# Moving the root-side products of both graph convolutions out of the phase between two segment sums and into those segment sums

## What was changed

The products with W1r (the root term of the first convolution) are computed in the second segment sum and left in a new buffer `mid`; the products with W2r (the root term of the second) are computed in the third. In both, one block's work stands in every second turn of the segment sum's loops, split over the two turns, and pairs rotate through four PSUM banks where they rotated through eight. The sage phase keeps the products with W1l and W2l; DVE adds the first to `mid` and ACT applies the ReLU in place. `mid` takes room in which expert weights lay: three experts of the last layer are loaded in the second segment sum, where it was ten there and two in the third, and the other nine in the routing phase.

```diff
+KEEP = 3
...
-        def segment_sum(which, table, extra_sp, counted):
-
+        def segment_sum(which, table, extra_sp, counted, side=None):
+
+            RES = 8 if side is None else 4
             WIDE = AW if counted else D
...
+                aside = side(ctx, sem) if side is not None else None
+                TURNS = PAIRS // UN
+                assert TURNS == 2 * NB + 5
+
+                def turns(eng, turn, beside=None):
+                    turn(0)
+                    if beside is None:
+                        with eng.Fori(1, TURNS) as t:
+                            turn(t)
+                        return
+                    early, late = beside
+                    for r in range(2):
+                        turn(2 * r + 1)
+                        early(r)
+                        turn(2 * r + 2)
+                        late(r)
...
+                    for r in range(NB, NB + 2):
+                        turn(2 * r + 1)
+                        early(r)
+                        turn(2 * r + 2)
+                        late(r)
...
-                        dve.tensor_tensor(a, a, banks[b][:, 0:WIDE], ALU.add).then_inc(s_acc, 1)
+                        dve.tensor_tensor(a, a, banks[b % RES][:, 0:WIDE], ALU.add).then_inc(s_acc, 1)
...
+                    turns(dve, lambda t: turn(t, isinstance(t, int) and t == 0), aside and aside[0](dve))
...
-                                at_least(pe, s_acc, (t - 1) * UN + (b + 1))
-                                pe.matmul(banks[b][:, 0:WIDE], hot[:, b, :], G[:, ds(at[j], WIDE)],
+                                at_least(pe, s_acc, t * UN + (b + 1 - RES))
+                                pe.matmul(banks[b % RES][:, 0:WIDE], hot[:, b, :], G[:, ds(at[j], WIDE)],
...
-        SAGE_AT = (HEAD[1] - 2) * MOE[1]["PER"]
+        MID_AT = KEEP * MOE[1]["PER"]
+        SAGE_AT = MID_AT + HID // P * NB * P
+        assert SAGE_AT + 8 * HID + D <= GAP
+        mid = wbuf[:, MID_AT:SAGE_AT].rearrange("p (j n) -> p j n", j=HID // P)
         W1 = wbuf[:, SAGE_AT:SAGE_AT + 4 * HID].rearrange("p (q n) -> p q n", q=4)
         W2 = wbuf[:, SAGE_AT + 4 * HID:SAGE_AT + 4 * HID + 8 * D].rearrange("p (q n) -> p q n", q=4)
-        experts_early = load_experts(1, m2_w, 0, HEAD[1] - 2)
+        experts_early = load_experts(1, m2_w, 0, KEEP)
+        s_sage = nc.alloc_semaphore("s_sage")
 
         def load_phase7(sp, sem, relay):
-            for to, w in ((W1[:, 0:2, :], g_w1l), (W1[:, 2:4, :], g_w1r), (W2, g_w2)):
+            for to, w in ((W1[:, 2:4, :], g_w1r), (W1[:, 0:2, :], g_w1l), (W2, g_w2)):
                 sp.dma_start(to, w).then_inc(s_sage, 16)
             experts_early(sp, sem, relay)
             sp.wait_ge(s_sage, 48)
 
-        s_sage = nc.alloc_semaphore("s_sage")
-        segment_sum(1, tab[1], load_phase7, True)
+        def past(r):
+            return isinstance(r, int) and r >= NB
+
+        def root_side(ctx, sem):
+            x_in = sb(ctx, "root_x", [P, D])
+            xT = sb(ctx, "root_xT", [P, 2 * P])
+            s_in, s_tp, s_tc, s_mm, s_out = (sem(f"root_{k}") for k in ("in", "tp", "tc", "mm", "out"))
+
+            def on_dve(dve):
+                def row(r):
+                    at_least(dve, s_tp, r)
+                    dve.tensor_scalar(x_in[:, :], rows(resid, r), stats[:, ds(r, 1), 0], stats[:, ds(r, 1), 1],
+                                      ALU.subtract, ALU.mult).then_inc(s_in, 1)
+                return lambda r: row(r) if not past(r) else None, lambda r: None
+
+            def on_act(act):
+                def turned(r):
+                    act.wait_ge(s_tp, r + 1)
+                    at_least(act, s_mm, r)
+                    act.copy(xT[:, :], banks[4][:, 0:2 * P]).then_inc(s_tc, 1)
+
+                def result(r):
+                    act.wait_ge(s_mm, r + 1)
+                    act.copy(mid[:, :, ds(r * P, P)], banks[5][:, :].rearrange("p (j n) -> p j n", j=4))\
+                        .then_inc(s_out, 1)
+
+                def early(r):
+                    if not isinstance(r, int) or r > 1:
+                        result(r - 2)
+                    if not isinstance(r, int) or 1 <= r <= NB:
+                        turned(r - 1)
+                return early, lambda r: None
+
+            def on_pe(pe):
+                def turn_row(r):
+                    pe.wait_ge(s_in, r + 1)
+                    at_least(pe, s_tc, r)
+                    for k in range(2):
+                        mm = pe.transpose(banks[4][:, k * P:(k + 1) * P], x_in[:, k * P:(k + 1) * P], ident[:, :])
+                    mm.then_inc(s_tp, 1)
+
+                def root(r):
+                    pe.wait_ge(s_tc, r + 1)
+                    at_least(pe, s_out, r)
+                    for j in range(4):
+                        for k in range(2):
+                            mm = pe.matmul(banks[5][:, j * P:(j + 1) * P], W1[:, 2 + k, j * P:(j + 1) * P],
+                                           xT[:, k * P:(k + 1) * P], start=(k == 0), stop=(k == 1))
+                    mm.then_inc(s_mm, 1)
+
+                def late(r):
+                    if isinstance(r, int) and r == 0:
+                        pe.wait_ge(s_sage, 48)
+                    if not past(r):
+                        turn_row(r)
+                    if not isinstance(r, int) or 1 <= r <= NB:
+                        root(r - 1)
+                return lambda r: None, late
+
+            return on_dve, on_act, on_pe
+
+        segment_sum(1, tab[1], load_phase7, True, root_side)
...
                 def turn_rows(t):
-                    pe.wait_ge(s_in, t * 2 + 2)
+                    pe.wait_ge(s_in, t + 1)
                     at_least(pe, s_tc, t - 1)
-                    for q in range(4):
-                        mm = pe.transpose(banks[t % 2][:, q * P:(q + 1) * P],
-                                          mx[:, t % 2, q // 2, (q % 2) * P:(q % 2 + 1) * P], ident[:, :])
+                    for q in range(2):
+                        mm = pe.transpose(banks[t % 2][:, q * P:(q + 1) * P], mx[:, t % 2, q * P:(q + 1) * P],
+                                          ident[:, :])
                     mm.then_inc(s_tp, 1)
 
                 def first_layer(g, j):
                     n = len(parts[g]) * P
                     if j == 0:
                         pe.wait_ge(s_tc, parts[g][-1] + 1)
-                    at_least(pe, s_ht, (g - 1) * 4 + j + 1)
-                    for q in range(4):
+                    at_least(pe, s_sum, (g - 1) * 4 + j + 1)
+                    for q in range(2):
                         mm = pe.matmul(banks[2 + j][:, 0:n], W1[:, q, j * P:(j + 1) * P], mxT[:, g % 2, q, 0:n],
-                                       start=(q == 0), stop=(q == 3))
+                                       start=(q == 0), stop=(q == 1))
                     mm.then_inc(s_m1, 1)
 
                 def second_layer(g, t):
                     pe.wait_ge(s_ht, g * 4 + 4)
-                    at_least(pe, s_z, (t - 1) * 2)
-                    a = (t - parts[g][0]) * P
+                    at_least(pe, s_z, t - 1)
                     for q in range(4):
-                        mm = pe.matmul(banks[6 + t % 2][:, :], hT[:, q, a:a + P], W2[:, q, :],
+                        mm = pe.matmul(banks[6 + t % 2][:, 0:D], mid[:, q, t * P:(t + 1) * P], W2[:, q, 0:D],
                                        start=(q == 0), stop=(q == 3))
                     mm.then_inc(s_m2, 1)
 
                 for t in parts[0]:
                     turn_rows(t)
                 for g in range(len(parts)):
-                    first_layer(g, 0)
+                    ahead = list(parts[g + 1]) if g + 1 < len(parts) else []
+                    for j in range(4):
+                        first_layer(g, j)
+                        if ahead:
+                            turn_rows(ahead.pop(0))
                     if g > 0:
                         for t in parts[g - 1]:
                             second_layer(g - 1, t)
-                    ahead = list(parts[g + 1]) if g + 1 < len(parts) else []
-                    for j in range(1, 4):
-                        first_layer(g, j)
-                        if ahead:
-                            turn_rows(ahead.pop(0))
-                    for t in ahead:
-                        turn_rows(t)
                 for t in parts[-1]:
                     second_layer(len(parts) - 1, t)
...
                 def relu(g, j):
-                    n = len(parts[g]) * P
-                    act.wait_ge(s_m1, g * 4 + j + 1)
-                    at_least(act, s_m2, parts[g][0])
-                    act.activation(hT[:, j, 0:n], banks[2 + j][:, 0:n], ACT.Relu, bias=B1[:, j:j + 1])\
-                        .then_inc(s_ht, 1)
+                    a, e = span(g)
+                    act.wait_ge(s_sum, g * 4 + j + 1)
+                    act.activation(mid[:, j, a:e], mid[:, j, a:e], ACT.Relu, bias=B1[:, j:j + 1]).then_inc(s_ht, 1)
...
```

(149 more changed lines are left out.)

## The computation

```python
def sage_conv(x, edge_index, Wl, bl, Wr):
    src, dst = (edge_index[0], edge_index[1])
    msg = x[src]
    agg = jax.ops.segment_sum(msg, dst, num_segments=N_NODES)
    cnt = jax.ops.segment_sum(jnp.ones((edge_index.shape[1],), x.dtype), dst, num_segments=N_NODES)
    agg = agg / jnp.maximum(cnt, 1.0)[:, None]
    return agg @ Wl.T + bl + x @ Wr.T
...
h = sage_conv(x, edge_index, W1l, b1l, W1r)
h = jax.nn.relu(h)
out = sage_conv(h, edge_index, W2l, b2l, W2r)
...
x = x + _L1_gnn_ref(_layernorm(x, axis=-1), edge_index, L1_gnn_W1l, L1_gnn_b1l, L1_gnn_W1r, L1_gnn_W2l, L1_gnn_b2l, L1_gnn_W2r)
```

## The kernel as it stood

| | us |
|---|---|
| median of 3 runs | 3407.23 (3405.73 to 3408.51) |
| profiled execution, its own time | 3407.12 |
| span of the profile | 3405.3 |
| PE busy | 2386.6 (70%) |
| DVE busy | 1671.1 (49%) |
| ACT busy | 824.8 (24%) |
| POOL busy | 2064.4 (61%) |

### Profiler output for the unedited kernel

One profiled execution on the slowest core, in us unless ns is written; L12 is line 12 of the kernel. 1 busy time (PEld: TensorE's weight loads), 2 busy tenths in 40 slices (PEclk: granted clock), 3 DMA queues, 4 the chain that ended last, 5 costly groups with the idle time before them and its releaser, 6 DMA issues. The chain is left out here.

```text
span 3405.3 us, 62985 instructions
## 1 busy us (share of the span) xinstructions
PE 2386.6 (70%) x7686; PEld 1463.6 (43%) x7687; DVE 1671.1 (49%) x4726; ACT 824.8 (24%) x3018; POOL 2064.4 (61%) x2135
## 2 busy tenths in 40 slices
PE   2998666666666999980366666799566667569980
PEld 1444334333354676660233333344333334456650
DVE  8778455555562222224455555421555555543338
ACT  1444333333321222220122222211222222102220
POOL 3777677777676777776477777400677777114430
PEclk9999777777766999995577777899677776569995
DMA  1100144444212111112434444200333333122122
GB/s 55 40 2 2 57 126 129 154 129 129 77 40 82 34 33 32 33 28 78 142 117 130 129 129 129 60 19 20 103 105 117 105 117 105 61 98 63 63 67 100
DMA packets 133715, 275.93 MB, mean 81 GB/s; under 512 B 48273, under 2 KB 78587, under 8 KB 130182
## 3 DMA queue, kind: packets, MB, share of 16 engines
q0 software_dynamic: 91616, 195.37, 19.7%
q1 hardware_dynamic: 35302, 72.96, 6.0%
q10 hardware_dynamic: 6720, 6.77, 0.6%
HBM read 237.86 MB, written 37.09 MB: 81 GB/s over the span
## 5 line engine op out<-in xcount | busy, mean ns | idle before, releaser
L632 POOL DMA_INDIRECT seg_table_G<-table,wbuf x1248 | 1184.0, 949 | 656.2 <-issue 357.0
L727 PE MATMUL bank<-seg_table_G,seg_table_hot 128*128 x2640 | 1047.8, 542 | 684.5 <-DVE seg_table_hot L666 476.0
L727 PEld LDWEIGHTS bank<-seg_table_G,seg_table_hot 128*128 128x128 f32 x2640 | 593.7, 254 | 1138.8 <-issue 1064.7
L711 ACT ACTIVATE seg_table_wl<-wbuf,minus 128x1 f32 x1320 | 377.9, 294 | 844.8 <-SPq L617 616.8
L673 DVE TENSOR_TENSOR wbuf<-wbuf,bank 128x256 f32 (+1 forms) x1320 | 556.0, 421 | 20.3 <-PE bank L727 4.7
L666 DVE TENSOR_SCALAR seg_table_hot<-iota_row,seg_table_wl 128x128 f32<-128x128 f32 x880 | 260.5, 296 | 480.0 <-ACT seg_table_wl L711 474.7
L197 POOL DMA_INDIRECT records<-rec,pos_dst x416 | 404.9, 973 | 126.8 <-issue 126.8
L1101 ACT ACTIVATE ff_hT<-bank,ff_b 128x128 f32<-128x128 f32 x704 | 194.5, 377 | 642.5 <-PE bank L1060 642.5
L1068 PE MATMUL bank<-wbuf,ff_hT 128*128 x1408 | 327.2, 382 | 7.5 <-ACT ff_hT L1101 3.5
L1050 PE MATMUL bank<-wbuf,ff_xT 128*128 x704 | 328.6, 603 | 1.6 <-DVE ff_xT L1114 1.4
L356 PE MATMUL bank<-wbuf 128*128 128x416 f32 x768 | 280.5, 526 | 52.1 <-ACT wbuf L322 52.1
(11 more groups left out here) (230 smaller groups left out, 1795.3 us busy)
## 6 DMA issues: line engine op xcount, KB each, us to landing
seg_table_G<-table,wbuf POOLq DMA_INDIRECT x1248
wbuf<-in_m_w SPq DMA_DIRECT2D x8, 2048.0 KB
wbuf<-in_m_w SPq DMA_DIRECT2D x16, 1024.0 KB
slots_y<-ff_y SPq DMA_DIRECT2D x56, 128.0 KB
records<-rec,pos_dst POOLq DMA_INDIRECT x416
table<-wbuf SPq DMA_DIRECT2D x2, 3200.0 KB
tokens_x<-wbuf ACTq DMA_DIRECT2D x10, 640.0 KB
cb_Y<-tokens_y SPq DMA_DIRECT2D x5, 1280.0 KB, 6.3
```

Of the source, the lines that this page charges most:

```text
L632: pool.indirect_dma_start(G[:, a:a + D], None, table[:, :], bass.IndirectOffsetOnAxis(recs[:, t + 1, 0:1].bitcast(i32), 0))\
L711: act.activation(wl[:, b, 1:2], r[:, 2:3], ACT.Identity, bias=minus[:, ds(blk[j], 1)]).then_inc(s_wl, 1)
L727: pe.matmul(banks[b][:, 0:WIDE], hot[:, b, :], G[:, ds(at[j], WIDE)], start=True, stop=True)\
```

## Forecast, written ahead of the run

The prediction took PE to bound the sage phase between the segment sums and POOL to bound the segment sums themselves. From 3407 us it took 93 off and added 12, giving 3326 us, range 3302 to 3368.

## On the chip

Change in run time: -2.9%.

| | before | after |
|---|---|---|
| median | 3407.03 us (4 runs, 3405.73 to 3408.51) | 3307.32 us (4 runs, 3304.22 to 3308.12) |
| ratio | | 0.9705, 95% interval 0.969 to 0.9719 |
| span of the profile | 3405.3 us | 3306.4 us |
| mean granted clock of TensorE | 0.805 | 0.829 |

A forecast was written before the change was run, and what follows sets the result against it.

The forecast's parts named there:

- The term for that phase: Sage phase, between the two segment sums: halving PE's products, columns and transposes removes 98 us, 5 return, about 93 us lost.
- let 5 us come back: Sage phase: the new hop from DVE's sum to ACT's ReLU and shorter matmuls with unchanged weight loads return 5 us.
- The term for the segment sums: Second and third segment sums: PE bursts at half clock and four banks for eight stall POOL, 6 us each, 12 together.
- it fits: Segment sums: a block's root work, 2.2 to 3 us of PE, then 1.8, fits idle time per two turns of about 20 us.
- a lockstep of PE, DVE and ACT: Both segment sums: four banks lengthen each pair of turns by 4 us, 216 us together, about 3530 us; 0.05 for any slowdown.
- The loads: Routing: nine expert loads, 9.4 MB at 198 GB/s, need 48 us of 100 us with DMA nearly idle, costing nothing.

## Looking back

### Why the prediction was right, and where its terms were off

The prediction said 3326 us: 93 us less in the phase between the segment sums, 12 us more in the segment sums, nothing in routing. Measured were 3307 us: 101.3 us less, 1.5 us more, nothing.

**The main cause.** The phase between the second and the third segment sum was bound by PE, which had matmul work in 189 of its 203 us at a granted clock of 0.96. The change moved half of the first layer's products, half of the second layer's columns and half of the transposes into the two segment sums: 195.6 us by groups became 103.4, and the phase went from 203.0 to 101.8 us. With only the first layer's root product moved and the second's left in the phase, the phase took 144.9 us and the kernel 3348.4 us: PE's second-layer group was 42.6 us longer and the phase 43.2 us. The segment sums took the moved work without growing, as POOL's gathers, one per 1.25 us, set their pace: they changed by 0.4 and 1.1 us.

**The term for that phase (93 us forecast, 101.3 us measured)** was right on PE's work and left out PE's idle time. PE's busy time in the phase fell by 93.7 us (189.2 to 95.5). The prediction had halved three groups, 98 us together, and let 5 us come back. By groups 5.6 us did come back, but not where it looked for them: it named shorter matmuls with the same weight loads and a new hop from DVE's sum to ACT's ReLU, while the second layer, whose matmuls became shorter, did halve (87.2 to 44.2 us) and PE shows no wait for the hop. The first layer kept 2.4 us and the transposes 2.6 us more than half; no run shows why. The other 7.5 us are PE's idle time in the phase, 13.8 us before and 6.3 after, for which the prediction had no term. About 4 us of it are a wait that it overlooked: DVE began the phase with 4.34 us for a bias load. With that wait put later, and the expert loads moved, the phase took 199.2 us, 3.9 us less. PE's waits for ACT's transposed rows fell as well, from 5.1 to 2.1 us.

**The term for the segment sums (12 us forecast, 1.5 us measured)** is the one that was most mis-sized. The prediction expected that a burst of PE work in each block and four banks for eight would stall POOL, which it took to be only a few tiles ahead of PE in the early turns. That stall did not come. Four banks alone changed the kernel by a ratio of 1.0002. The burst was 2.6 us of PE's busy time a block in the second segment sum and 2.3 us in the third, near the prediction's own figures, but POOL's waits for PE in the first 120 us were 2.0 us against 3.9 before. With the root matmuls issued twice, 84 us more of PE's busy time in the two segment sums, the kernel took 3307.0 us, so even that cost nothing; issued four times they cost 60 us, most of it spread evenly over the blocks.

**Part of the room for the side work came with a higher clock.** In one and the same 100 us of the second segment sum PE was granted 0.75 before, 0.83 with the side work, 0.91 with the root matmuls twice, and 1.00 with them four times. The mean is a mix of 1.2 and 2.4 GHz, and there the fuller engine had the higher level for more of the time, so the pairs' own matmuls were busy for 344 us of the second segment sum before, 323 us in the changed kernel and 287 us with the root matmuls doubled. The Trainium skill, page "TensorE: Matmul & The Clock Gate", section "What's actually happening", says that "activity releases the throttle"; these four clocks agree. A busier PE did not always get more, though: in 100 us of the third segment sum, with the root matmuls four times, it was busy for 88.2 us and granted 0.84, less than the 1.00 that it had in the second with 82.6 us. What makes the difference no run shows.

**The prediction's reason for "it fits" was only half the reason.** It compared PE's work with PE's idle time and said nothing of the order of the steps. With all steps of a block's root work in one place of the loop, the same work on the same engines, the kernel took 3450.8 us, 143 us more than the changed kernel and more than the kernel before. In the second segment sum, which bore 114 us of that, the scarce engine was ACT, though it is busy for only 28 of 100 us in the changed kernel: some 3 us pass before each group of four activations of 1.1 us, so it needs 16.6 us of the 18.9 us in which POOL issues the gathers of two turns. The changed kernel adds 0.96 us of copies to it, which never wait, as PE's part stands half a cycle ahead. With the steps together ACT waited in each block, 3.05 us for the transposes and 2.24 us for the products in the cycle that was read; its groups, copies and waits fill the 22.8 us of that cycle, and POOL waited 105.7 us for PE. This account is a sum over ACT's trace; no run relieved ACT alone. So the gain needs both: spare time under POOL's pace, and an order in which no engine waits for another within the block. The prediction did name a lockstep of PE, DVE and ACT as the strongest way to lose, 4 us in each pair of turns and about 3530 us in all, but laid it to four banks. What brings such a loss is the placing of the steps: 4.6 us a block in the second segment sum and 1.3 in the third.

**The loads (nothing forecast, nothing measured).** Routing took 101.6 us before and after. The nine loads of 1 MB were done after some 26 us of it, where the prediction had reckoned 48 us with 198 GB/s. Taking them out of the segment sums did not speed those up: with the loads moved alone they took 535.9 and 533.6 us, for 534.7 and 534.1.

What is not settled: the 3 us before each group of four on ACT stand in the trace as idle time. Its rows mostly name SP, which hands on the arrival of a tile, but the gaps were as long with all steps in one place, where POOL, far ahead, stood waiting for PE to free a tile, so the arrival of tiles is hardly what was short. The program has register loads there, and no run took those away.

### What to carry to other kernels

Work can leave an exposed, PE-bound phase for a phase that another engine paces, and there cost next to nothing; what has to be counted for it is each engine's whole cycle, with its gaps, against the pace of the slowest, and not its busy share. Steps of a side chain belong at places in the loop where the partner's result is already there: the same steps in one place turned a gain of 100 us into a loss of 43. And when a phase is cut, look at what its first instruction waits for; here a bias load that was needed much later held it for 4 us.

### What the hardware showed

In one 100 us stretch of the second segment sum, from 171 to 498 matmul instructions, PE's busy time went from 67.4 to 82.6 us only, with the granted clock from 0.75 to 1.00; in the third segment sum 315 instructions kept it busy for 88.2 us at 0.84. ACT, busy for 28 of 100 us, had hardly 2.3 us to spare in 18.9 because of the 2.7 to 3.4 us before every group of four activations. POOL's pace of a gather per 1.25 us (949 ns and 0.30 us of issue) was the same with three expert loads beside it as with ten.
